# Two transformer layers on one core: the first unit's maxima in four batches behind 12 pairs

## The edit

The first unit's scores begin behind 12 pairs of maxima. Its slots 0 to 11 take three pairs of maxima each, and from slot 12 on the distance is 24 pairs again. Its maxima are split, transposed, copied and sent in four batches of 8 pairs, needed in slots 0, 4, 8 and 12. The second layer's operands are read by head groups: first the four j of both halves with the mask rows, then the other four, where it was one half after the other. The first unit's parts are made by ScalarE (two casts) and VectorE (two subtractions). Memsets, loads and the waits of the results' sends are placed elsewhere.

```diff
...
@@ -251,7 +252,8 @@
 
         Z_WRITES, M_DMAS = 3, 2
 
-        PAIRS_U, LEAD = 32, 24
+
+        PAIRS_U, LEAD, FIRST = 32, 24, 12
         N_PAIRS = PAIRS_U * U
         EXPERTS_FROM = 4
 
@@ -275,12 +277,30 @@
 
         def reads_of(u):
 
-            return 16 * sum(4 if layer(v) == 0 else 32 for v in range(u % 3, u + 1, 3))
+            return 16 * sum(4 if layer(v) == 0 else 16 for v in range(u % 3, u + 1, 3))
+
+        def late_reads_of(u):
+
+            return 16 * 16 * sum(layer(v) == 1 for v in range(u % 3, u + 1, 3))
 
         def pairs_at(u, slot):
 
+            if u == 0 and slot < LEAD - FIRST:
+                return list(range(FIRST + 3 * slot, FIRST + 3 * slot + 3))
             q = LEAD + PAIRS_U * u + 2 * slot
             return [v for v in (q, q + 1) if v < N_PAIRS]
+
+        def batch(u, a):
+
+            return 2 * u + a + 2
+
+        def batches_left(u, a):
+
+            return 2 * (a + 1) if u == 1 else batch(u - 1, a) + 1
+
+        def m_rows_of(u):
+
+            return 16 * M_DMAS * (u + 2)
 
 
 
@@ -312,13 +332,12 @@
             return SLOTS_U * (U - 2) + EXPERTS_FROM + expert_work.index(("expert", e)) // 2
 
 
-        taken = [("max", q) for q in range(LEAD)]
+        taken = [("max", q) for q in range(FIRST)]
         for u in range(U):
             for slot in range(SLOTS_U):
                 for jj in range(2):
                     taken.append(("score", 2 * (SLOTS_U * u + slot) + jj))
-                    if len(pairs_at(u, slot)) > jj:
-                        taken.append(("max", pairs_at(u, slot)[jj]))
+                    taken += [("max", q) for q in (pairs_at(u, slot)[jj:jj + 1] if jj == 0 else pairs_at(u, slot)[1:])]
                 taken += [("gate0", g) for g in gates_at(u, slot, "pair")]
                 taken += expert_work_at(u, slot)
         turn = {job: i for i, job in enumerate(taken)}
...
@@ -436,25 +457,40 @@
                     sp.dma_start((QO, KO)[side][0][64 * half:64 * half + PROD_ROWS, a:a + n],
                                  src[:, 8 * half + a:8 * half + a + n, :]).then_inc(landed, 16)
 
-        def operand_reads_1(sp, p, half):
-
-            if half == 0:
+        def operand_reads_1(sp, p, a):
+
+            if a == 0:
                 for side in range(2):
                     sp.wait_ge(z_written[side], 16 * Z_WRITES * (p + 1))
                 sp.wait_ge(exp_done, 32 * (p - 2))
-            for j in range(8):
-                for side, t in ((0, QO), (1, KO)):
-                    rows = t[p % 3][64 * half:64 * half + PROD_ROWS, j, :]
-                    src = z_dram[p % 2][side].rearrange("s (d c) (h t) -> h (s d) c t", c=H, t=32)[8 * half + j]
-                    sp.dma_start(rows.rearrange("p (c t) -> p c t", c=H), src).then_inc(qk_rows[p % 3], 16)
-            if p < B + 3:
+            for j in range(4 * a, 4 * a + 4):
+                for half in range(2):
+                    for side, t in ((0, QO), (1, KO)):
+                        rows = t[p % 3][64 * half:64 * half + PROD_ROWS, j, :]
+                        src = z_dram[p % 2][side].rearrange("s (d c) (h t) -> h (s d) c t", c=H, t=32)[8 * half + j]
+                        sp.dma_start(rows.rearrange("p (c t) -> p c t", c=H), src).then_inc(
+                            (qk_rows, late_rows)[a][p % 3], 16)
+            if a == 0 and p < B + 3:
                 sp.wait_ge(mask_ready, 1)
-                dst = QO[p % 3][64 * half + MASK_ROW:64 * half + MASK_ROW + NB]
-                src = mask_q[:].rearrange("p c b t -> p (c b t)").unsqueeze(1).to_broadcast([NB, 8, S])
-                sp.dma_start(dst, src).then_inc(mask_rows, 16)
+                for half in range(2):
+                    dst = QO[p % 3][64 * half + MASK_ROW:64 * half + MASK_ROW + NB]
+                    src = mask_q[:].rearrange("p c b t -> p (c b t)").unsqueeze(1).to_broadcast([NB, 8, S])
+                    sp.dma_start(dst, src).then_inc(mask_rows, 16)
+
+        def first_max_rows(sp, s):
+
+            sp.wait_ge(mT_ready, s + 1)
+            for half in range(2):
+                row = 64 * half + M_ROW
+                sp.dma_start(QO[0][row:row + 3, 2 * s:2 * s + 2, :],
+                             mT[6 * half:6 * half + 6, s % 2, :]).then_inc(m_rows[s % 2], 16)
+
+        def first_mp(s):
+
+            return mp[:, s // 2].rearrange("p t h i j -> p t (h i j)")[:, :, 12 * (s % 2):12 * (s % 2) + 12]
 
         def max_rows(sp, u, a):
-            sp.wait_ge(mT_ready, 2 * u + a + 1)
+            sp.wait_ge(mT_ready, batch(u, a) + 1)
             for half in range(2):
                 row = 64 * half + M_ROW
                 sp.dma_start(QO[u % 3][row:row + 3, 4 * a:4 * a + 4, :],
@@ -468,17 +504,27 @@
                 load_meta(sp)
                 for e in range(2, 4):
                     load_places(sp, e)
-            max_rows(sp, u, 1)
+            if u == 0:
+                first_max_rows(sp, 1)
+                row_constants(sp, 2)
+                first_max_rows(sp, 2)
+            else:
+                max_rows(sp, u, 1)
             if p < U:
                 operand_writes(sp, p, 0)
+                if u == 0:
+                    first_max_rows(sp, 3)
                 operand_writes(sp, p, 1)
-                if u < 2:
-                    for dst, src in expert_loads[0:2] if u == 0 else expert_loads[2:3]:
+                if u in (1, 2):
+                    for dst, src in expert_loads[0:2] if u == 1 else expert_loads[2:3]:
                         sp.dma_start(dst, src).then_inc(experts_loaded, 16)
                 if layer(p) == 0:
                     operand_reads_0(sp, p)
                 else:
                     operand_reads_1(sp, p, 0)
+            if u == 0:
+                for dst, src in loads:
+                    sp.dma_start(dst, src).then_inc(loaded, 16)
             if u == U - 2:
                 for e in range(4, 7):
                     load_places(sp, e)
@@ -534,9 +580,9 @@
                 pool.wait_ge(meta_in, 16 * E)
             pool.wait_ge(y_copied, e + 1)
             for j in range(JE):
-                if e < 3:
-
-                    pool.wait_ge(exp_done, 2 * result_slot(e) + 2 + j)
+                if e < E - 1:
+
+                    pool.wait_ge(exp_done, 2 * result_slot(e) + 2 + (j if e < E - 2 else j // 2))
                 pool.indirect_dma_start(out=y_tokens[:], out_offset=bass.IndirectOffsetOnAxis(
                     ap=meta[:].bitcast(I32)[:, e, j, 0:1], axis=0), in_=y_sb[e % 2][:, j, :],
                     in_offset=None).then_inc(y_sent[e % 2], 16)
@@ -555,13 +601,31 @@
             eng.wait_ge(part_ready[side], base + 2)
             eng.tensor_tensor(part[2][:, side, :], f, part[1][:, side, :], ALU.subtract).then_inc(part_ready[side], 1)
 
+        def first_rest(dve, side):
+
+            f = qk_f[:, side, :]
+            dve.wait_ge(qk_f_ready, side + 1)
+            dve.wait_ge(part_ready[side], 1)
+            dve.tensor_tensor(f, f, part[0][:, side, :], ALU.subtract).then_inc(rest_ready[side], 1)
+
+        def third_part(dve, side):
+            dve.wait_ge(part_ready[side], 2)
+            dve.tensor_tensor(part[2][:, side, :], qk_f[:, side, :], part[1][:, side, :], ALU.subtract).then_inc(
+                part_ready[side], 1)
+
         def split_max(pool, u, a):
-            bt = 2 * u + a
             m, r = (v[:, a].rearrange("p t (h j) -> p t h j", h=2) for v in (mx, mr))
-            q = mp[:, a]
-            pool.wait_ge(max_read, PAIRS_U // 2 * (bt + 1))
-            if bt >= 2:
-                pool.wait_ge(mT_ps, bt - 1)
+            pool.wait_ge(max_read, PAIRS_U // 2 * (2 * u + a + 1))
+            pool.wait_ge(mT_ps, batches_left(u, a))
+            max_parts(pool, batch(u, a), m, r, mp[:, a])
+
+        def first_split_max(pool, s):
+            m, r = (v[:, s // 2].rearrange("p t (h j) -> p t h j", h=2)[:, :, :, 2 * (s % 2):2 * (s % 2) + 2]
+                    for v in (mx, mr))
+            pool.wait_ge(max_read, PAIRS_U // 4 * (s + 1))
+            max_parts(pool, s, m, r, first_mp(s).rearrange("p t (h i j) -> p t h i j", h=2, i=3))
+
+        def max_parts(pool, bt, m, r, q):
             pool.tensor_copy(q[:, :, :, 0, :], m).then_inc(m_chain, 1)
             pool.wait_ge(m_chain, 3 * bt + 1)
             pool.tensor_tensor(r, m, q[:, :, :, 0, :], ALU.subtract).then_inc(m_chain, 1)
@@ -662,11 +726,18 @@
                 send_results(pool, 2)
             if spread:
                 scatter(pool, n, (0, 1), u, 0)
-            split_max(pool, u, 1)
+            if u == 0:
+                first_split_max(pool, 1)
+            else:
+                split_max(pool, u, 1)
             if u < 2:
                 empty_setup_pool(pool, u)
+            if u == 0:
+                first_split_max(pool, 2)
             if p < U:
                 parts(pool, p, 0)
+                if u == 0:
+                    first_split_max(pool, 3)
                 if spread:
                     scatter(pool, n, (2,), u, 5)
```

(119 more changed lines are left out.)

## The program it belongs to

```python
x = L0_attn_x                       # (4, 512, 128)
xn = _layernorm(x, axis=-1)
x = x + _L0_attn_ref(xn, ...) + _L0_ffn_ref(xn, ...)
xn = _layernorm(x, axis=-1)
x = x + _L1_attn_ref(xn, ...) + _L1_ffn_ref(xn, ...)

# both attentions:
scores = jnp.einsum('bhqd,bhkd->bhqk', q, k) / math.sqrt(HEAD_DIM)
scores = jnp.where(mask[None, None], scores, jnp.float32(-1000000000.0))   # second layer only
attn = jax.nn.softmax(scores, axis=-1)
out = jnp.einsum('bhqk,bhkd->bhqd', attn, v)
```

## Where the time went without the edit

| | us |
|---|---|
| time, median of 3 runs | 523.8 (522.73 to 524.35) |
| the profiled execution, its own time | 524.54 |
| its span | 522.7 |
| TensorE busy | 457.8 (88%) |
| VectorE busy | 398.7 (76%) |
| ScalarE busy | 329.8 (63%) |
| GpSimd busy | 266.9 (51%) |

### Profiler output for the unedited kernel

The page is one execution under the profiler, slowest core; times in us unless marked ns, Lnnn a source line. Parts: engine busy times, 40 slices in busy tenths (PEclk is TensorE's granted clock), DMA queues, the critical chain, the costliest instruction groups (busy, mean ns, idle before and its releaser), DMA issues.

```text
span 522.7 us, 9469 instructions
## 1 busy us (share of the span) xinstructions
PE 457.8 (88%) x3442; PEld 176.9 (34%) x3442; DVE 398.7 (76%) x558; ACT 329.8 (63%) x435; POOL 266.9 (51%) x503
## 2 busy tenths in 40 slices
PE   3455989999999999999999988987999999999964
PEld 1201224324432443243424222221245453455512
DVE  4699789996999699969995988798886778623304
ACT  2201677776777677857775777777766657677561
POOL 6871085724535473787378658874202223163343
PEclk9755799999999999999999999999999999999975
DMA  3786439434920361635162636365721111010035
GB/s 85 234 234 103 75 109 274 148 146 153 172 91 16 124 62 16 68 133 74 19 68 81 123 33 69 103 113 67 95 55 36 41 54 50 2 53 20 26 96 174
DMA packets 140734, 48.27 MB, mean 92 GB/s; under 512 B 109954, under 2 KB 135058, under 8 KB 139858
## 3 DMA queue, kind: packets, MB, share of 16 engines
q1 hardware_dynamic: 138386, 42.93, 38.9%
q0 software_dynamic: 2304, 4.76, 2.7%
HBM read 22.81 MB, written 23.14 MB: 88 GB/s over the span
## 4 chain that ended last, share of the span: by engine, by line
PE 55%; DVE 18%; ACT 9%; issue 9%; SPq 5%; DMA 2%; POOL 0%; ACTq 0%; POOLq 0%; DVEq 0%
PE ps L783 14%; DVE mx L1158 11%; PE ps L767 9%; PE ps L752 7%; ACT PT L998 6%; SPq L449 4%; PE ps L832 4%; PE ps L824 3%; PE ps L713 2%; PE ps L825 2%; PE ps L807 2%; PE ps L847 2%; PE ps L844 2%; PE ps L808 2%; DMA QO<-mask_q 1%
## 5 line engine op out<-in xcount | busy, mean ns | idle before, releaser
L1158 DVE TENSOR_REDUCE mx<-ps 128x2 f32<-128x1024 f32 x256 | 307.4, 1220 | 59.2 <-PE ps L752 55.8
L998 ACT ACTIVATE PT<-ps 128x1024 f32<-128x1024 f32 x256 | 258.6, 1025 | 110.8 <-PE ps L767 105.1
L783 PE MATMUL ps<-PT,Vp 128*32 128x512 f32 x1024 | 139.8, 619 | 4.3 <-ACT PT L998 4.1
L752 PE MATMUL ps<-KO,QO 48*128 48x512 bf16 (+1 forms) x512 | 104.1, 404 | 34.1 <-ACT PT L998 15.7
L767 PE MATMUL ps<-QO,KO 59*128 59x512 bf16 x512 | 100.7, 392 | 1.3 <-DVE mx L1158 1.1
L540 POOL DMA_INDIRECT y_tokens<-expert_io,meta x40 | 38.5, 961 | 67.5 <-ACT expert_io L1033 52.5
L767 PEld LDWEIGHTS ps<-QO,KO 59*128 59x128 bf16 x512 | 24.5, 93 | 139.3 <-issue 75.4
L1180 DVE SCALAR_TENSOR_TENSOR th<-th,ps 128x320 f32<-128x320 f32 (+1 forms) x56 | 25.5, 455 | 31.9 <-ACT th L1018 31.6
L752 PEld LDWEIGHTS ps<-KO,QO 48*128 48x128 bf16 (+1 forms) x512 | 25.6, 96 | 63.3 <-ACT PT L998 29.3
L528 POOL DMA_INDIRECT x_places<-xe,place_i x32 | 31.8, 993 | 20.7 <-ACT PT L998 14.9
L565 POOL CAST mp<-mx 128x32 bf16<-128x32 f32 x16 | 3.4, 211 | 72.9 <-DVE mx L1158 69.0
(11 more groups left out here) (167 smaller groups left out, 492.0 us busy)
## 6 DMA issues: line engine op xcount, KB each, us to landing
z<-part SPq DMA_DIRECT2D x16, 384.0 KB, 2.6
z<-part SPq DMA_DIRECT2D x16, 256.0 KB, 3.0
QO<-z SPq DMA_DIRECT2D x64, 48.0 KB
KO<-z SPq DMA_DIRECT2D x64, 48.0 KB
x_places<-expert_io SPq DMA_DIRECT2D x2, 1300.0 KB, 7.3
expert_io<-x_places SPq DMA_DIRECT2D x8, 320.0 KB, 3.5
QO<-z SPq DMA_DIRECT2D x6, 384.0 KB
KO<-z SPq DMA_DIRECT2D x6, 384.0 KB
```

Of the source, the lines that this page charges most:

```text
L752: mm = pe.matmul(ps[:, 2 * pair + half, :], rows_of(QO[u % 3], half, 2 * s + jj, rows, (qt, qt + 1)), rows_of(KO[u % 3], half, 2 * s + jj, ...
L783: last = pe.matmul(ps[32 * g:32 * g + 32, PV_BANK, :], Vp[u % 2][:, k, head(s, g), :], PT[:, (2 * t + g % 2) % 4, g // 2, :], start=(s % 2 ...
L998: act.activation(PT[:, e % 4], ps[:, 2 * pair:2 * pair + 2, :], ACT.Exp).then_inc(exp_done, 1)
L1158: dve.tensor_reduce(mx[:, a, qt, col:col + 5:4], ps[:, 2 * pair:2 * pair + 2, :], AX_X, ALU.max, negate=True).then_inc(max_read, 1)
```

## Timing with the edit

Change in run time: +0.94%.

The changed kernel takes 529.4 us (527.8 to 531.47, 10 runs), the kernel before in the same series 524.08 us (522.73 to 527.24, 10 runs). The ratio is 1.0094 with a 95% interval of 1.0068 to 1.0121: slower by about 5 us. The profiled execution took 528.9 us, and its span is 527.2 us, 4.5 us more than before.

The account below looks back on a forecast made before the run. VectorE's reads of maxima were taken to limit the kernel ahead of the first score. From 523.8 us, 5.5 lost by slot 12 and 2 won in the second layer gave 527.3, stated as 526.8 us for better overlap, range 520.5 to 531.

Parts of the forecast that it names:

- The twelve reads are worth 13.6 us, but the start moves only to 46.5 us: Ahead of the first scores: twelve reads leave, but GpSimd's dequantization until 39.0 us holds the first exponential to 4 us earlier.
- The 4.6 us from the rows' DMA to the exponential: First unit's start: the stretch from the DMA of the first rows to the first exponential, taken over at 4.6 us.
- VectorE idles for some 8 us behind its twelfth read: Ahead of the first scores: VectorE finishes its twelve reads at 38.4 us, then stands idle some 8 us.
- The first parts on two engines win at most 0.3 us: First unit's parts: splitting them over two engines wins at most 0.3 us, as SyncE issues its six writes one after another.
- Slots 0 to 11: 47 us for three reads each, and 2 us of wait in slot 4: First unit's slots: reads 41.8 us plus VectorE's other work about 5 us, and about 2 us waiting for rows.
- So slot 12 begins at 95.5 us, 5.5 us late: First unit: slot 12 begins at about 95.5 us instead of 90, a loss of 5.5 us.
- The second layer gives 2 us back: Second layer: reading operands by head groups removes TensorE's two waits for mask rows, 2.0 us, so 2 us back.
- The sum, 526.8 us: Whole kernel: 523.8 + 5.5 - 2 = 527.3 us, given as 526.8 us; chance of slower 0.55.
- the 0.5 us taken off for a better overlap: Whole kernel: the sum of 527.3 us was given as 526.8 us, as overlap may be a little better.

## Looking back

### Why the time rose by 5 us, and what the prediction had of it

**The main cause** is in the first unit. With 12 pairs ahead instead of 24, the first exponential came only 5.2 us earlier (50.53 to 45.30 us), while the twelve slots that now take three reads each grew by 8.6 us (39.5 to 48.2 us), with VectorE busy for 44.9 of the 48.2. The start was held by GpSimd: it dequantizes the int8 weights, until 39.2 us, before it splits the first eight maxima, which VectorE had read at about 33.5 us. TensorE works in order and had the transposes of that batch behind ten pairs, so it waited there for 7.5 us, and VectorE stood idle for 5.9 and 1.8 us. This is shown: with the dequantization placed behind the split, and nothing else different, the split began at 33.64 us, the first exponential at 39.71 us, slot 12 at 87.82 instead of 93.45 us, and the kernel took 522.85 us, a ratio of 0.9993 (0.9975 to 1.001) to the kernel before where the changed kernel has 1.0094. The slots' part is shown as well: with 16 pairs ahead, and so three reads in eight slots only, the twelve slots took 44.7 us, and with 24 pairs ahead and two reads in each (the transposes behind 20 pairs) 40.5 us.

Point by point:

- *The twelve reads are worth 13.6 us, but the start moves only to 46.5 us, since the split stands behind the dequantization.* Right. The split began at 39.23 us (forecast 39.0), the exponential at 45.30 us. The 4.6 us from the rows' DMA to the exponential were 3.6: before, the pairs still being read stood in that stretch too.
- *VectorE idles for some 8 us behind its twelfth read.* The amount is right (7.7 us), the place wrong: 5.9 us of it came behind the tenth read and only 1.8 behind the twelfth. That TensorE has the transposes ahead of the eleventh pair was overlooked. It cost an expectation too: with all 24 pairs ahead and the transposes still behind ten, the kernel took 532.0 us instead of the expected 524.5 at most; with the transposes behind 20 pairs it took 526.2 us.
- *The first parts on two engines win at most 0.3 us.* The first read began at 24.28 instead of 24.76 us, but this doesn't tell what the parts are worth: in five more kernels with the new parts it began between 24.00 and 24.50 us, in one with the old parts at 24.52.
- *Slots 0 to 11: 47 us for three reads each, and 2 us of wait in slot 4.* They took 48.2 us. TensorE waited 0.92 us for the rows in slot 4, half of what was forecast, so the 47 us for the rest held. Against two reads a slot (40.5 us, with 24 pairs ahead and the transposes behind 20) three reads cost 7.6/12 = 0.6 us a slot.
- *So slot 12 begins at 95.5 us, 5.5 us late.* It began at 93.45 us, 3.4 us late; the start came 1.2 us earlier than forecast, and the slots took 0.8 us less than the 49 us. By the batch sent in slot 14 it was 3.95 us.
- *The second layer gives 2 us back.* This is the step that failed. The waits for the mask rows went, and the two half units were 0.85 us shorter each, 1.7 us. But 2.2 us were lost at a burst of 128 small matmuls, unit 6's value projection, which is made during unit 5: the burst took 1.92 instead of 1.58 us, and behind it TensorE stood 1.77 us with nothing to wait for. So the second layer as a whole cost 0.5 us. Read by head groups alone, in the kernel before, the operands won 0.9 us (522.89 us, ratio 0.9983), since the same place took 1.0 us of the 1.7 back.
- *The sum, 526.8 us.* The direction held, and the measured 529.4 us lies inside 520.5 to 531. The step was 3.5 us by its terms, 3 us as given (the 0.5 us taken off for a better overlap came from no row, and nothing in the traces returned it), and 5.3 us between the medians (4.5 us between the traces): the first unit was taken 1.5 us too dear (4.0 and not 5.5), the second layer 2.5 us too cheap. The two errors took part of each other away, so that the forecast lies as near as it does is in part luck.

**What of the gap stays open.** It stands behind the same burst in all six kernels that hold the first unit's new order (the changed kernel and five made from it), 1.2 to 1.8 us long. It isn't there in the kernel before, nor in the one with head groups alone, where the burst (1.91 us) and the next value matmuls (1.68 us) are drawn out instead. Full DMA engines aren't its cause: in the changed kernel's gap they were 11 to 15% busy, and with SyncE's writes moved behind the burst the gap was still 1.40 us and the kernel took 528.87 us. The page's instruction queue moved 28 packets and 0.46 MB, 16 KB each:

```profile
q8 instruction: 28, 0.46, 0.4%
```

In all eight traces one packet of this queue sets out 0.4 to 0.6 us behind the burst's beginning and takes 1.0 to 1.7 us. Where there is a gap, it begins within 0.3 us of that packet's landing, and no other packet of the queue moves in it. But the two kernels without a gap have that packet at the same place, so it alone doesn't explain the gap. No run here shifted the program alone. That TensorE's next instructions came late is thus one explanation, argued and not shown.

### What to carry to other kernels

Before an engine's lead is cut, follow the whole way from the lead's last result to the first consumer, through every engine's program order: here an unrelated job on GpSimd held the start, so that twelve reads worth 13.6 us brought it forward by 5.2 us, and moved into the slots they cost 8.6 us on VectorE. Where an in-order engine waits for a slower one, count what stands behind the wait, for that is what runs dry. And when a wait goes away, look at the next half unit too, for part of the gain may stay there.

### What the runs showed of the hardware

In unit 5 the burst of 128 matmuls took 1.58 to 1.92 us in the seven kernels that have the DRAM writes ahead of it, and 1.53 us in the one with those writes moved away. Behind it TensorE stood still for 1.2 to 1.8 us with every input there, in six kernels at the same place in the program; the traces of the kernel before and of the head groups alone don't show this.

Eight value matmuls that take 1.06 us were slower just behind that burst in two traces, for different reasons. They took 1.68 us with head groups alone, at a granted clock of 1.00, and why stays open. With 24 pairs ahead and the transposes behind 20 they took 1.93 us: TensorE had stood still for 1.83 us, and the granted clock then fell to 0.50, the level of 1.2 GHz, until it was back at 1.00 (2.4 GHz) from 348 us on. In the five other kernels with the gap, of up to 1.77 us, the clock stayed at 1.00.
